# A decoder layer on one core: self-attention parts in 2 bytes, bias rows of the experts loaded earlier, and two prologue steps in another order

## The chip, the core and the metric

The kernel runs on one core of a Trainium2 chip. It is one program for one decoder layer, launched once. The metric is the device time of one execution in microseconds (us); lower is better. The core has five engines that run side by side, each taking its own instructions in order: PE (matrix products and transposes, which are also products, with an identity), DVE (vector work), ACT (functions of one operand, copies with a scale), POOL (small work, some transfers) and SP (which issues nearly all transfers). They wait for each other through semaphores. PE, DVE and ACT share PSUM, in which every product lands; the rest of the data is in SBUF.

## What is computed

The input `x` is 2048 rows of 256. The layer adds three things in turn: self-attention over all 2048 rows with queries and keys from one vector `q`, cross-attention in 4 heads of 64 over a context of 1601 rows under a mask, and a feed-forward part in which each row goes to one of 4 experts (256 to 1024 to 256). The parts that the change touches:

```python
def _layernorm(x, axis=-1, eps=1e-05):
    m = jnp.mean(x, axis=axis, keepdims=True)
    v = jnp.var(x, axis=axis, keepdims=True)
    return (x - m) / jnp.sqrt(v + eps)

def _L0_attn_ref(hidden_states, Wq, bq, Wv, bv, anomaly_matrix):
    input_norm = jnp.linalg.norm(hidden_states, axis=-1, keepdims=True)
    scaled = hidden_states / (input_norm + 1e-09)
    q = jnp.einsum('bsh,oh->bso', scaled, Wq) + bq
    v = jnp.einsum('bsh,oh->bso', scaled, Wv) + bv
    tq = jnp.einsum('bsh,hk->bsk', q, anomaly_matrix)
    scores = jnp.einsum('bsh,bth->bst', q, tq) / jnp.sqrt(jnp.float32(HIDDEN))
    probs = jax.nn.softmax(scores, axis=-1)
    ctx = jnp.einsum('bst,bth->bsh', probs, v)
    return ctx * input_norm
...
def _L0_ffn_ref(x, W1, b1, W2, b2, Wg, bg):
    gate_logits = jnp.einsum('bld,de->ble', x, Wg) + bg
    idx = jnp.argmax(jax.nn.softmax(gate_logits, axis=-1), axis=-1)
    h = jax.nn.gelu(jnp.einsum('bld,edf->belf', x, W1) + b1[None, :, None, :], approximate=False)
    y = jnp.einsum('belf,efd->beld', h, W2) + b2[None, :, None, :]
    return jnp.einsum('beld,ble->bld', y, jax.nn.one_hot(idx, N_EXPERTS, dtype=x.dtype))

x = x + _L0_attn_ref(_layernorm(x, axis=-1), ...)
x = x + _L0_xattn_ref(_layernorm(x, axis=-1), ctx_1024, mask_BxSxS2_bf1, ...)
x = x + _L0_ffn_ref(_layernorm(x, axis=-1), ...)
```

In the self-attention the rows of `scaled` have a length of at most one, since they are divided by their norm, and the probabilities before the division by their sum are at most one, since the greatest score of the row is taken off.

## The kernel before

**Two parts of a number.** PE takes 4-byte numbers in a form of less accuracy (`F32R`). So each operand is split into a high part, which ACT makes with a copy, and a low part, which DVE makes by subtraction (`low`, line 1358; line 1360 is its instruction), and each product is made three times: high by high, high by low, low by high (`three`, line 719, its products on line 724). The probabilities and values of the cross-attention are kept in 2 bytes (`F16`) already: there the values are scaled with `v_scale` so that their greatest is `V_TOP`.

**Prologue (0 to about 95 us).** SP loads `x` in four groups of 512 rows (`x_all`, lines 429 and 433), with the three weights of the self-attention (`w_raw`, line 431) behind the first group. DVE makes row statistics of a group (`statistics_pro`, lines 1366 to 1371), POOL takes two powers of them (lines 619 and 620), and DVE makes the norms and scales the rows (`scale_rows`, lines 1377 to 1387, with its result again in `x_all`). PE transposes the rows (line 748), ACT and DVE split them (`xt_pro`), and PE makes `q` (into `keys_self`, with the bias, lines 1163 and 1419), the values (`v_tmp` on line 1432, then `vals_self`) and `u`, which is `q` times the anomaly matrix (`u_out`, lines 1147 and 1399). The loop over the groups `g` on DVE is lines 1415 to 1458; it ends each group with a part of the context (`ctx_t`). `u` of a group goes to memory (line 447) once the context part of that group is there, and ACT writes the next group's `u` into the same buffer when that transfer has landed. Then follow keys and values of the cross-attention.

**Loop over 16 tiles of 128 rows.** `run_pipeline` (line 405) runs `body` for 18 steps: in step `j` the self-attention of tile `j`, the cross-attention of tile `j-1` and the end of the cross-attention and the routing of tile `j-2` are worked on together. The order on each engine is written out by hand in that engine's `body`. In the self part of a tile PE makes 2048 scores per row (line 724, tile `u_tile`), DVE their maximum, ACT the exponentials (`exp_self`, line 1310), PE transposes them in four pieces of 512 (`self_flip`, line 815), ACT and DVE split each piece into `ps_self` (`self_hi`, line 1220, and `self_lo`, line 1501), and PE multiplies it with `vals_self` (`self_values`, line 818): 12 products of 128 by 256 for a piece, 48 for a tile. `ps_self` has three buffers for the four pieces. DVE then divides by the sum and adds (`x1`, line 1619), with `norms` as a factor. In every step SP also loads a piece of the expert weights (`w_piece`), ACT and POOL split it, and SP writes both parts to memory (`w1_dram`, `w2_dram`). POOL sends a tile's finished rows to their expert's region by an indirect transfer (line 683), and its next work on the record (line 643) and, behind that, the mask of the next tile (line 654) wait for its landing.

**Behind the loop.** When the last self scores are made, SP loads the split expert weights (`w1s`, 8 transfers of 1024 KB, line 535), then the bias rows `b1_row` and `b2_row`, broadcast to all partitions (lines 550 and 551, 2.5 MB), and later `w2s` (line 540). These tiles lie in SBUF where tiles of the loop lay (`ffn`, line 128, and `keep`, line 146, begin at one address). Then 19 blocks of 128 rows go through their experts, from about 686 us to the end.

## Time and profile before

| | us |
|---|---|
| median of 3 runs | 823.52 (822.39 to 825.96) |
| the profiled execution: its own time | 824.94 |
| its span, first to last instruction | 823.0 |

In the span PE is busy 92%, DVE 76%, ACT 56% and POOL 20%. A busy PE is not PE at its peak: products are pipelined, and a row's length holds the time of its way through the array, so that how close two products start tells more than their length. By stage:

| stage | us | PE busy | DVE busy | granted clock | share of DMA |
|---|---|---|---|---|---|
| prologue, groups 0 and 1 | 22 to 49 | 22.84 of 27 | 25.91 | 1.00 | 0.17 |
| prologue, keys and values of the cross-attention | 66 to 95 | 27.36 of 29 | 17.77 | 0.94 | 0.15 |
| tile 0 | 95 to 116 | 16.78 of 21 | 7.60 | 0.84 | 0.45 |
| tiles in full pipeline | 116 to 600 | 477.38 of 484 | 404.73 | 1.00 | 0.26 |
| end of the loop | 600 to 642 | 35.36 of 42 | 31.87 | 0.92 | 0.82 |
| experts | 686 to 823 | 128.72 of 137 | 91.67 | 1.00 | 0.11 |

The granted clock is the share of full speed (2.4 GHz) that PE was given; its two levels are 1.2 and 2.4 GHz. In the rows below `PEld` is the loading of PE's stationary operand, a name ahead of `<-` is what is written, and the number in brackets is how long the engine stood idle before the instruction, with what ended it.

### The profile page before, as it was taken

How to read it: one execution, taken by the hardware profiler on the slowest of the kernel's cores; microseconds unless marked ns; L12 is line 12 of the kernel's file. 1: busy time of each engine (PE TensorE's matmuls, PEld its weight loads, DVE VectorE, ACT ScalarE, POOL GpSimd, SP SyncE). 2: the span in 40 equal slices, each digit the busy share in tenths (PEclk: the TensorE clock that was granted, in tenths of full speed). 3: DMA queues.
4: the chain of work that ended last, by engine and by line, in shares of the span. 5: the costliest groups of instructions: out<-in, count | busy, mean ns of one | idle time of the engine just before them, and what ended most of it. 6: DMA issues, size and time to landing. Idle time of an engine off the chain costs nothing. (4 is left out here: it accounts for less than half of the span.)

```text
span 823.0 us, 19881 instructions
## 1 busy us (share of the span) xinstructions
PE 760.4 (92%) x6226; PEld 686.0 (83%) x6227; DVE 629.1 (76%) x1608; ACT 457.3 (56%) x930; POOL 165.5 (20%) x254
## 2 busy tenths in 40 slices
PE   3878889999999999999999999999997768999996
PEld 2768779899898898988988889899895657999996
DVE  4983746797898888888889888888886754777773
ACT  2554536666766667666666666666664612444342
POOL 3100121212303123031230312303212011222221
PEclk9999989999999999999999999999999959999999
DMA  6233233213233131231312314213189290111110
GB/s 218 72 106 108 64 131 121 102 33 109 61 112 106 38 111 62 97 106 38 123 61 85 106 38 131 76 62 106 39 288 368 88 335 27 37 41 39 39 33 15
DMA packets 51146, 80.94 MB, mean 98 GB/s; under 512 B 4894, under 2 KB 29216, under 8 KB 50976
## 3 DMA queue, kind: packets, MB, share of 16 engines
q1 hardware_dynamic: 49232, 75.63, 27.2%
q0 software_dynamic: 1872, 4.76, 1.6%
q8 instruction: 24, 0.39, 0.2%
q14 instruction: 18, 0.15, 0.1%
HBM read 45.60 MB, written 35.18 MB: 98 GB/s over the span
## 5 line engine op out<-in xcount | busy, mean ns | idle before, releaser
L1135 ACT ACTIVATE ps_cross<-flip 128x512 f16<-128x512 f32 (+1 forms) x256 | 124.8, 515 | 110.4 <-PE flip L847 89.3
L1360 DVE TENSOR_TENSOR ps_cross<-flip,ps_cross 128x512 f16<-128x512 f32 (+1 forms) x256 | 145.0, 584 | 29.4 <-ACT ps_cross L1135 28.5
L1321 ACT ACTIVATE exp_cross<-exp_cross,xneg 128x1024 f32<-128x1024 f32 (+1 forms) x128 | 122.7, 960 | 28.0 <-DVE xneg L1520 28.0
L847 PE MATMUL flip<-ident,exp_cross 128*128 128x128 f32 (+1 forms) x832 | 130.9, 280 | 6.7 <-DVE ps_cross L1360 3.6
L836 PE MATMUL scores<-keys_cross,qt 128*128 128x402 f32 x512 | 126.8, 369 | 4.9 <-DVE xneg L1520 3.1
L847 PEld LDWEIGHTS flip<-ident,exp_cross 128*128 128x128 f32 (+1 forms) x832 | 95.2, 142 | 14.2 <-DVE ps_cross L1360 5.1
L724 PE MATMUL scores<-keys_self,u_tile 128*128 128x512 f32 x384 | 102.2, 403 | 4.3 <-issue 2.4
L823 PE MATMUL flip<-vals_self,ps_self 128*128 128x256 f32 x768 | 104.1, 290 | 0.0
L858 PE MATMUL cross_out<-vals_cross,ps_cross 128*128 128x128 f16 (+1 forms) x832 | 100.6, 222 | 0.2 <-DVE ps_cross L1360 0.2
L823 PEld LDWEIGHTS flip<-vals_self,ps_self 128*128 128x128 f32 x768 | 97.2, 195 | 0.0
L860 PE MATMUL cross_out<-vals_cross,ps_cross 128*128 128x64 f16 (+1 forms) x832 | 94.0, 194 | 0.0
L858 PEld LDWEIGHTS cross_out<-vals_cross,ps_cross 128*128 128x128 f16 (+1 forms) x832 | 75.2, 100 | 20.6 <-issue 14.7
L836 PEld LDWEIGHTS scores<-keys_cross,qt 128*128 128x128 f32 x512 | 86.3, 191 | 5.6 <-DVE xneg L1520 3.3
L724 PEld LDWEIGHTS scores<-keys_self,u_tile 128*128 128x128 f32 x384 | 67.7, 188 | 17.0 <-issue 3.2
L860 PEld LDWEIGHTS cross_out<-vals_cross,ps_cross 128*128 128x128 f16 (+1 forms) x832 | 74.0, 99 | 1.0
L1520 DVE CUSTOM_DVE_ANT_0 exp_cross<-scores,mask_bias,xneg 128x804 f32<-128x804 f32 x64 | 67.5, 1055 | 6.8 <-PE scores L836 3.8
L1520 DVE CUSTOM_DVE_ANT_0 exp_cross<-scores,mask_bias 128x804 f32<-128x804 f32 x64 | 63.2, 987 | 6.7 <-POOL mask_bias L654 2.6
L724 PE MATMUL scores<-w1s,xt_f 128*128 x228 | 57.9, 402 | 0.1
L1126 PE MATMUL cross_out<-w2s,ht 128*128 x456 | 56.7, 280 | 1.2 <-DVE ht L1360 1.2
L1126 PEld LDWEIGHTS cross_out<-w2s,ht 128*128 128x128 f32 x456 | 53.6, 188 | 1.5 <-issue 1.4
L1507 DVE TENSOR_REDUCE smax<-scores 128x1 f32<-128x512 f32 x64 | 42.9, 686 | 12.3 <-PE scores L724 10.4
L1360 DVE TENSOR_TENSOR ps_self<-flip,ps_self 128x512 fp32r<-128x512 f32 x64 | 43.7, 684 | 8.8 <-ACT ps_self L1135 8.7
(199 smaller groups left out, 1210.4 us busy)
## 6 DMA issues: line engine op xcount, KB each, us to landing
rows_dram<-pads SPq DMA_DIRECT2D x17, 520.0 KB, 4.0
w_piece<-W SPq DMA_DIRECT2D x32, 256.0 KB, 2.9
w_dram<-w_high SPq DMA_DIRECT2D x32, 256.0 KB, 2.3
w_dram<-w_piece SPq DMA_DIRECT2D x32, 256.0 KB, 2.7
w1s<-w_dram SPq DMA_DIRECT2D x8, 1024.0 KB, 12.4
w2s<-w_dram SPq DMA_DIRECT2D x8, 1024.0 KB, 12.5
u_dram<-u_out SPq DMA_DIRECT2D x4, 1024.0 KB, 5.9
u_tile<-u_dram SPq DMA_DIRECT2D x16, 256.0 KB, 2.7
```

The source lines that it names most:

```text
L724: mm = pe.matmul(out, lhs(a, c), rhs(b, c), start=(n == 0 and first), stop=(n == 3 * C - 1 and last))
L823: mm = pe.matmul(self_out[:, 0:D], ps_self[:, g % 3, a, n * P:(n + 1) * P], vals_self[:, m, b, :], start=(m == 0 and a == 0 and b == 0), s ...
L836: mm = pe.matmul(scores[:, n, 0:KB], qt[:, h, :], keys_cross[:, part, h, n * KB:(n + 1) * KB], start=(part == 0), stop=(part == 1))
L847: tr = pe.transpose(flip[0:rows, bank(use), n * P:(n + 1) * P], exp_cross[:, h % 2, m * P:m * P + rows], ident[:, :])
L858: pe.matmul(cross_out[:, h * P:(h + 1) * P], ps_cross[0:rows, g, 0, n * P:(n + 1) * P], vals_cross[0:rows, m, h, :, :], start=(m == 0), st ...
L860: mm = pe.matmul(cross_out[:, h * P:h * P + HD], ps_cross[0:rows, g, 1, n * P:(n + 1) * P], vals_cross[0:rows, m, h, 0, :], start=False, s ...
L1126: mm = pe.matmul(cross_out[:, 0:D], ht[:, a, f, :], w2s[:, bass.ds(off2 + (p * FC + f) * D, D)], start=(f == 0 and a == 0 and p == 0), sto ...
L1135: return act.activation(out, in_, ACT.Copy, **kw)
L1321: act.activation(exp_cross[:, h % 2, cols], exp_cross[:, h % 2, cols], ACT.Exp, bias=xneg[:, h % 2, 1:2], scale=-1.0, accum_out=xden[:, ha ...
L1360: return dve.tensor_tensor(out, full, hi, ALU.subtract)
L1507: dve.tensor_reduce(smax[:, n:n + 1], scores[:, n, :], AX.X, ALU.max).then_inc(max_part, 1)
L1520: dve.tensor_tensor_reduce(exp_cross[:, h % 2, cols].rearrange("p (n s) -> p n s", n=2), scores[:, 2 * half:2 * half + 2, 0:KB], mask_bias ...
```

## The change

It has three parts, and their helpers.

**Self parts in 2 bytes.** `vals_self` and `ps_self` become `F16`. The values are multiplied by `self_scale[:, 0:1]` on ACT (high part) and in one instruction with the subtraction on DVE (low part); the probabilities by the constant `P_TOP` in the same places. `ps_self` gets four buffers, one for each piece. The scale comes from a bound of the values: DVE sums the squares of `Wv`, PE adds them over partitions (one product with one column), POOL takes the root, DVE adds the greatest `|bv|`. The reciprocals go into `self_scale`, and once, behind the prologue's other work, into `norms`. `exp_self` and `ps_self` move into the room that `vals_self` gives up.

**b1 and b2 loaded in tile 0.** The two bias rows are loaded behind the first expert weight piece and no longer behind `w1s`; they get a place in SBUF of their own.

**Order on DVE in the prologue.** The statistics of group 1 and the scaling of group 0's rows come ahead of the low parts of the weights, and the scaling of group 1 ahead of the third of them. PE's first transposes wait for each tile of rows and no longer for all four.

DVE at the start of the prologue, before (the names are as above; `BN_STATS`, `BN_AGGR` and `var_eps` are the statistics, `norms` to `x_all` the scaling):

```order
L1366 BN_STATS stats_pro<-x_all 128x6 x4
L1369 BN_AGGR mv_pro<-stats_pro 128x2 x4
L1371 TENSOR_SCALAR var_eps<-mv_pro 128x4
L1360 TENSOR_TENSOR w_self<-w_raw,w_self 128x512
L1377 SCALAR_TENSOR_TENSOR norms<-rstd_pro,std_pro 128x4
L1380 TENSOR_SCALAR norm_eps<-norms 128x4
L1382 RECIPROCAL norm_inv<-norm_eps 128x4
L1384 TENSOR_TENSOR row_scale<-norm_inv,rstd_pro 128x4
L1387 TENSOR_SCALAR x_all<-x_all,mv_pro,row_scale 128x256 x4
L1360 TENSOR_TENSOR w_self<-w_raw,w_self 128x512
L1360 TENSOR_TENSOR xt_pro<-flip,xt_pro 128x512 x2
L1366 BN_STATS stats_pro<-x_all 128x6 x4
```

and after:

```order
L1385 BN_STATS stats_pro<-x_all 128x6 x4
L1388 BN_AGGR mv_pro<-stats_pro 128x2 x4
L1390 TENSOR_SCALAR var_eps<-mv_pro 128x4
L1385 BN_STATS stats_pro<-x_all 128x6 x4
L1388 BN_AGGR mv_pro<-stats_pro 128x2 x4
L1390 TENSOR_SCALAR var_eps<-mv_pro 128x4
L1396 SCALAR_TENSOR_TENSOR norms<-rstd_pro,std_pro 128x4
L1399 TENSOR_SCALAR norm_eps<-norms 128x4
L1401 RECIPROCAL norm_inv<-norm_eps 128x4
L1403 TENSOR_TENSOR row_scale<-norm_inv,rstd_pro 128x4
L1406 TENSOR_SCALAR x_all<-x_all,mv_pro,row_scale 128x256 x4
L1379 TENSOR_TENSOR w_self<-w_raw,w_self 128x512 x2
```

The statistics stand twice in a row now, the scaling behind both, and the first two low parts of the weights behind that.

DVE in group 0 behind the first `q`, before:

```order
L1419 SCALAR_TENSOR_TENSOR keys_self<-scores,bq_col,keys_self 128x512 x2
L1360 TENSOR_TENSOR xt_pro<-flip,xt_pro 128x512 x2
L1366 BN_STATS stats_pro<-x_all 128x6 x4
L1369 BN_AGGR mv_pro<-stats_pro 128x2 x4
L1371 TENSOR_SCALAR var_eps<-mv_pro 128x4
L1432 TENSOR_TENSOR v_tmp<-scores,bv_row 128x256 x2
L1360 TENSOR_TENSOR vals_self<-v_tmp,vals_self 128x256 x2
```

and after (`v_bound` holds the bound, `self_scale` the scale):

```order
L1442 SCALAR_TENSOR_TENSOR keys_self<-scores,bq_col,keys_self 128x512 x2
L1447 COPY v_bound<-cross_out 128x1
L1379 TENSOR_TENSOR xt_pro<-flip,xt_pro 128x512 x2
L1385 BN_STATS stats_pro<-x_all 128x6 x4
L1388 BN_AGGR mv_pro<-stats_pro 128x2 x4
L1390 TENSOR_SCALAR var_eps<-mv_pro 128x4
L1453 TENSOR_REDUCE v_bound<-bv_row 128x1
L1456 TENSOR_TENSOR v_bound<-v_bound 128x1
L1458 TENSOR_SCALAR v_bound<-v_bound 128x1
L1460 RECIPROCAL self_scale<-v_bound 128x1
L1461 TENSOR_SCALAR self_scale<-v_bound 128x1
L1469 TENSOR_TENSOR v_tmp<-scores,bv_row 128x256 x2
```

The copy behind `keys_self` and the last five rows are new; the first `v_tmp` of the prologue follows behind them.

SP around the first tile, after, where nothing stood between `w_piece` and `u_tile` before:

```order
L478 DMA mask_tile<-mask 128x1601
L485 DMA w_piece<-W 128x512
L486 DMA w_piece<-W 128x2x256
L510 DMA b_row<-b 128x4096
L511 DMA b_row<-b 128x1024
L472 DMA u_tile<-u_dram 128x512
L491 DMA w_dram<-w_high 128x512
```

and behind the loop before, where `w2s` now follows `w1s`:

```order
L492 DMA rows_dram<-pads 128x4x260 x2
L535 DMA w1s<-w_dram 128x2x1024 x8
L550 DMA b_row<-b 128x4096
L551 DMA b_row<-b 128x1024
L540 DMA w2s<-w_dram 128x4x512 x8
```

The two `b_row` transfers went from the second place to the first.

```diff
+SELF_TOP = 16384.0
+P_TOP = 16384.0
...
-    b1_row = sb("b1_row", [P, E * DF], F32, ffn)
-    b2_row = sb("b2_row", [P, E * D], F32, ffn)
...
-    vals_self = sb("vals_self", [P, T, 2, D], F32R, keep)
+    vals_self = sb("vals_self", [P, T, 2, D], F16, keep)
+    exp_self = sb("exp_self", [P, N], F32, keep)
+    ps_self = sb("ps_self", [P, 4, 2, 512], F16, keep)
...
-    exp_self = sb("exp_self", [P, N], F32, loop)
-    ps_self = sb("ps_self", [P, 3, 2, 512], F32R, loop)
...
+    b1_row = sb("b1_row", [P, E * DF], F32, loop)
+    b2_row = sb("b2_row", [P, E * D], F32, loop)
...
         load_piece(0)
+        sp.dma_start(b1_row[:, :], bass.AP(io["b1"].tensor, 0, [[0, P], [1, E * DF]])).then_inc(b_loaded, 16)
+        sp.dma_start(b2_row[:, :], bass.AP(io["b2"].tensor, 0, [[0, P], [1, E * D]])).then_inc(b_loaded, 16)
         sp.wait_ge(padding_set, 4)
...
         load_w1(3)
-        sp.dma_start(b1_row[:, :], bass.AP(io["b1"].tensor, 0, [[0, P], [1, E * DF]])).then_inc(b_loaded, 16)
-        sp.dma_start(b2_row[:, :], bass.AP(io["b2"].tensor, 0, [[0, P], [1, E * D]])).then_inc(b_loaded, 16)
         sp.wait_ge(cross_scores_ready, 8 * T)
...
         for g in range(4):
+            if g == 2:
+                pool.wait_ge(bound_step, 3)
+                pool.tensor_tensor(v_bound[:, 2:3], v_bound[:, 1:2], plus_half[:, 0:1], ALU.pow).then_inc(bound_rooted, 1)
             cols = slice(4 * g, 4 * g + 4)
...
                     pe.wait_ge(u_lo_ready, C * (g - 1) + o + 1)
+                if g == 0 and o == 1:
+                    pe.wait_ge(bound_step, 3)
                 out = self_out if o == 0 else cross_out
...
             for c in range(C):
-                pe.wait_ge(rows_scaled, 4 * (g + 1))
                 if g:
+                    pe.wait_ge(rows_scaled, 4 * (g + 1))
                     pe.wait_ge(pro_xt_lo, C * (g - 1) + c + 1)
                 for n in range(4):
+                    if g == 0:
+                        pe.wait_ge(rows_scaled, n + 1)
                     tr = pe.transpose(flip[:, c, n * P:(n + 1) * P], x_all[:, 4 * g + n, c * P:(c + 1) * P], ident[:, :])
...
                       lambda b, c: xt_pro[:, g % 2, b, c, :]).then_inc(pro_q_ready, 1)
+            if g == 0:
+                pe.wait_ge(bound_step, 2)
+                pe.matmul(cross_out[:, 0:1], ones[:, :], bound16[:, :], start=True, stop=True).then_inc(bound_summed, 1)
             if g < GROUPS - 1:
...
                 for a, b in ((0, 0), (0, 1), (1, 0)):
-                    mm = pe.matmul(self_out[:, 0:D], ps_self[:, g % 3, a, n * P:(n + 1) * P], vals_self[:, m, b, :],
+                    mm = pe.matmul(self_out[:, 0:D], ps_self[:, g, a, n * P:(n + 1) * P], vals_self[:, m, b, :],
                                    start=(m == 0 and a == 0 and b == 0), stop=(m == T - 1 and a == 1))
...
                 act.wait_ge(pro_v_biased, 4 * g + n + 1)
-                copy(vals_self[:, 4 * g + n, 0, :], v_tmp[:, n % 2, :]).then_inc(pro_v_hi, 1)
+                act.wait_ge(self_scale_step, 2)
+                act.activation(vals_self[:, 4 * g + n, 0, :], v_tmp[:, n % 2, :], ACT.Copy,
+                               scale=self_scale[:, 0:1]).then_inc(pro_v_hi, 1)
             u_hi(g)
...
             act.wait_ge(self_flipped, 4 * j + g + 1)
-            if g == 3:
-                act.wait_ge(self_p_used, 4 * j + 1)
-            elif k >= 1:
-                act.wait_ge(self_p_used, 4 * j if g == 0 else 4 * j + g - 3)
-            copy(ps_self[:, g % 3, 0, :], flip[:, bank(("s", g)), :]).then_inc(self_p_hi, 1)
+            if k >= 1:
+                act.wait_ge(self_p_used, 4 * j + g - 3)
+            copy(ps_self[:, g, 0, :], flip[:, bank(("s", g)), :], scale=P_TOP).then_inc(self_p_hi, 1)
...
         statistics_pro(0)
+        statistics_pro(1)
+        scale_rows(0)
         for n in range(3):
-            if n == 1:
-                scale_rows(0)
             dve.wait_ge(self_w_hi, n + 1)
...
                 xt_lo_pro(0)
-                statistics_pro(1)
-        scale_rows(1)
+                dve.tensor_tensor_reduce(v_tmp[:, :, :].rearrange("p c n -> p (c n)"), w_raw[:, 1, :, :].rearrange("p c n -> p (c n)"),
+                                         w_raw[:, 1, :, :].rearrange("p c n -> p (c n)"), 1.0, 0.0, ALU.mult, ALU.add,
+                                         v_bound[:, 0:1]).then_inc(bound_step, 1)
+                scale_rows(1)
+                dve.wait_ge(bound_step, 1)
+                dve.tensor_scalar(bound16[:, :], v_bound[:, 0:1], 1.02, None, ALU.mult).then_inc(bound_step, 1)
         dve.wait_ge(biases_loaded, 64)
...
                                          op1=ALU.subtract).then_inc(pro_q_lo, 1)
+            if g == 0:
+                dve.wait_ge(bound_summed, 1)
+                dve.tensor_copy(v_bound[:, 1:2], cross_out[:, 0:1]).then_inc(bound_step, 1)
             if g < GROUPS - 1:
...
                 statistics_pro(g + 2)
+            if g == 0:
+                dve.tensor_reduce(v_bound[:, 3:4], bv_row[:, :], AX.X, ALU.max, apply_absolute_value=True).then_inc(bound_step, 1)
+                dve.wait_ge(bound_step, 4)
+                dve.wait_ge(bound_rooted, 1)
+                dve.tensor_tensor(v_bound[:, 4:5], v_bound[:, 2:3], v_bound[:, 3:4], ALU.add).then_inc(bound_step, 1)
+                dve.wait_ge(bound_step, 5)
+                dve.tensor_scalar(v_bound[:, 5:6], v_bound[:, 4:5], 1e-30, 1.0 / SELF_TOP, ALU.max, ALU.mult).then_inc(bound_step, 1)
+                dve.wait_ge(bound_step, 6)
+                dve.reciprocal(self_scale[:, 0:1], v_bound[:, 5:6]).then_inc(self_scale_step, 1)
+                dve.tensor_scalar(self_scale[:, 1:2], v_bound[:, 5:6], 1.0 / P_TOP, None, ALU.mult).then_inc(self_scale_step, 1)
+                dve.wait_ge(self_scale_step, 2)
             for n in range(4):
...
                         dve.wait_ge(pro_v_biased, 4 * g + m + 1)
-                        low(vals_self[:, 4 * g + m, 1, :], v_tmp[:, m % 2, :],
-                            vals_self[:, 4 * g + m, 0, :].bitcast(F32)).then_inc(pro_v_lo, 1)
+                        dve.scalar_tensor_tensor(out=vals_self[:, 4 * g + m, 1, :], in0=v_tmp[:, m % 2, :], scalar=self_scale[:, 0:1],
+                                                 in1=vals_self[:, 4 * g + m, 0, :], op0=ALU.mult,
+                                                 op1=ALU.subtract).then_inc(pro_v_lo, 1)
             if g < GROUPS - 2:
...
                                                  op1=ALU.subtract).then_inc(cross_v_lo, 1)
+        dve.wait_ge(norm_step, 16)
+        dve.tensor_scalar(norms[:, :], norms[:, :], self_scale[:, 1:2], None, ALU.mult).then_inc(norm_step, 1)
+        dve.wait_ge(norm_step, 17)
         dve.wait_ge(cross_v_lo, MC)
...
             dve.wait_ge(self_p_hi, 4 * j + g + 1)
-            low(ps_self[:, g % 3, 1, :], flip[:, bank(("s", g)), :], ps_self[:, g % 3, 0, :].bitcast(F32)).then_inc(self_p_lo, 1)
+            dve.scalar_tensor_tensor(out=ps_self[:, g, 1, :], in0=flip[:, bank(("s", g)), :], scalar=P_TOP,
+                                     in1=ps_self[:, g, 0, :], op0=ALU.mult, op1=ALU.subtract).then_inc(self_p_lo, 1)
```

## Rows read from the trace of the kernel before

**Rows 1.** Windows of the core: busy us by engine, granted clock, DMA share, GB/s

```profile
116.00:600.00 484.00, 477.38 (x4278) 431.74 (x4276) 404.73 (x1038) 316.47 (x650) 106.44 (x141) 1.00 0.26 84
```

**Rows 2.** Timeline of DVE, prologue: start, length, line, operation, count, idle before

```profile
4.35 1.41 DVE L1366 BATCH_NORM_STATS2 stats_pro<-x_all 128x6 f32<-128x256 f32 x4 [3.41 <-DMA x_all<-x]
...
6.20 0.17 DVE L1371 TENSOR_SCALAR var_eps<-mv_pro 128x4 f32<-128x4 f32 x1
...
8.84 0.69 DVE L1360 TENSOR_TENSOR w_self<-w_raw,w_self 128x512 fp32r<-128x512 f32 x1 [2.47 <-ACT w_self L1135]
...
10.26 1.38 DVE L1387 TENSOR_SCALAR x_all<-x_all,mv_pro,row_scale 128x256 f32<-128x256 f32 x4
...
21.59 1.41 DVE L1419 SCALAR_TENSOR_TENSOR keys_self<-scores,bq_col,keys_self 128x512 fp32r<-128x512 f32 x2
...
26.19 0.75 DVE L1432 TENSOR_TENSOR v_tmp<-scores,bv_row 128x256 f32<-128x256 f32 x2
...
47.62 0.98 DVE L1360 TENSOR_TENSOR ctx_t<-ctx_raw,ctx_t 128x804 fp32r<-128x804 f32 x1
```

**Rows 3.** Issues of line 433 (x_all after its first group)

```profile
L433 SPq DMA_DIRECT2D x_all<-x x3: 469/507/537, 2.9 to 3.9; - x3
DMA to landing us min/median/max: 6.8/7.8/8.7
```

**Rows 4.** Timeline of PE in the prologue, first product

```profile
15.22 5.19 PE L724 MATMUL scores<-xt_pro,w_self 128*128 128x512 f32 x12 [1.50 <-DVE xt_pro L1360]
```

**Rows 5.** Timeline of ACT in the prologue, u of group 2

```profile
55.01 0.60 ACT L1147 ACTIVATE u_out<-flip 128x512 fp32r<-128x512 f32 x1 [1.20 <-DMA u_dram<-u_out]
```

**Rows 6.** Groups by line and shape: busy us, mean ns, idle before

```profile
L1360 DVE TENSOR_TENSOR vals_self<-v_tmp,vals_self 128x256 fp32r<-128x256 f32 x16 | 6.1, 422 | 1.2 <-ACT vals_self L1135 1.1
...
L1485 DVE SCALAR_TENSOR_TENSOR vals_cross<-v_f,v_scale,vals_cross 128x256 f16<-128x256 f32 x13 | 5.8, 478 | 0.0
...
L1135 ACT ACTIVATE vals_self<-v_tmp 128x256 fp32r<-128x256 f32 x16 | 6.0, 418 | 17.3 <-DVE v_tmp L1432 17.3
...
L1199 ACT ACTIVATE vals_cross<-v_f,v_scale 128x256 f16<-128x256 f32 x13 | 6.0, 502 | 0.1
...
L1399 DVE SCALAR_TENSOR_TENSOR u_out<-flip,u_out 128x512 fp32r<-128x512 f32 x4 | 2.8, 688 | 4.0 <-ACT u_out L1147 4.0
```

**Rows 7.** Timeline of PE: self values of one tile, cross values

```profile
404.62 3.04 PE L823 MATMUL flip<-vals_self,ps_self 128*128 128x256 f32 x24
...
407.50 1.04 PE L847 MATMUL flip<-ident,exp_cross 128*128 128x128 f32 x8
...
628.49 0.22 PE L858 MATMUL cross_out<-vals_cross,ps_cross 128*128 128x128 f16 x1
...
629.09 0.22 PE L858 MATMUL cross_out<-vals_cross,ps_cross 128*128 128x128 f16 x1
```

**Rows 8.** Timelines of DVE and PE in the tile of rows 7

```profile
399.84 0.69 DVE L1360 TENSOR_TENSOR ps_self<-flip,ps_self 128x512 fp32r<-128x512 f32 x1
...
400.58 0.65 PE L815 MATMUL flip<-ident,exp_self 128*128 128x128 f32 x4
...
407.94 0.48 DVE L1619 SCALAR_TENSOR_TENSOR x<-flip,scoef,x_tile 128x256 f32<-128x256 f32 x1 [0.87 <-PE flip L823]
```

**Rows 9.** Timelines of POOL and DVE behind the last tile's self part

```profile
624.53 1.08 POOL L683 DMA_INDIRECT rows_dram<-record,dest_i  x1 [1.10 <-DVE dest_i L1710]
...
631.65 0.40 POOL L643 COPY record<-x_old 128x256 f32<-128x256 f32 x1 [6.04 <-issue]
...
634.42 0.99 DVE L1520 CUSTOM_DVE_ANT_0 exp_cross<-scores,mask_bias 128x804 f32<-128x804 f32 x1 [2.58 <-POOL mask_bias L654]
```

**Rows 10.** A window behind the last tile, as rows 1

```profile
630.00:635.00 5.00, 3.06 (x36) 2.56 (x34) 1.86 (x3) 1.28 (x3) 2.33 (x3) 1.00 1.00 420
```

**Rows 11.** DMA issues: queue, count, median us to landing

```profile
rows_dram<-record,dest_i POOLq DMA_INDIRECT x16, 2.7
```

**Rows 12.** Timeline of ACT in tile 0

```profile
101.53 1.06 ACT L1135 ACTIVATE w_high<-w_piece 128x1024 fp32r<-128x1024 f32 x1 [6.07 <-DMA w_piece<-W]
```

More of the change, by code:

```diff
@@ L162, in emit @@
     v_tmp = sb("v_tmp", [P, 2, D], F32, pro)
+    v_bound = sb("v_bound", [P, 6], F32, pro)
+    bound16 = sb("bound16", [P, 1], BF16, pro)
     stats_pro = sb("stats_pro", [P, T, 6], F32, pro)
@@ L261, in emit @@
     pro_v_hi = sem("pro_v_hi")
+    bound_step = sem("bound_step")
+    bound_summed = sem("bound_summed")
+    bound_rooted = sem("bound_rooted")
+    self_scale_step = sem("self_scale_step")
     pro_v_lo = sem("pro_v_lo")
```

1 line of the change is left out of this document (added).

## The prediction, written before the changed kernel was run

> **What bounds the kernel now.** I read three views: the windows by stage, then the timelines of the engines where a stage has a wait, then the groups by shape for the length of one instruction. In the windows the reader is to see that from 116 to 600 us PE is busy 477.38 of 484 us and DVE 404.73 [rows 1]: the tiles are PE's, with DVE close behind. Inside a tile the two hand the lead to each other. The fourth piece's transposes start at 400.58, just when DVE's low part of the third piece ends (399.84 + 0.69 = 400.53), so there PE waits for DVE; at 407.94 DVE starts `x1` after 0.87 us of idling for PE's self values [rows 8], so there DVE waits for PE. A shorter product counts between these two points, and not ahead of the first. In the prologue DVE is without idle time from the first `keys_self` at 21.59 to the context part of group 1, which ends at 47.62 + 0.98 = 48.60 [rows 2]; behind it ACT waits for the store of `u`, still 1.20 us at 55.01 [rows 5], and that store is issued only behind this context part. So what DVE gets more to do up to 48.6 moves the end of the prologue one for one. Behind the loop DVE idles 2.58 us at 634.42 for the mask, which POOL makes behind line 643, and POOL waited 6.04 us there for its transfer to land [rows 9], in a stretch in which the DMA share is 1.00 at 420 GB/s [rows 10].
>
> **The self products in 2 bytes.** One tile's third and fourth pieces are 24 products from 404.62 to the next operation at 407.50: 2.88 / 24 = 0.120 us each [rows 7]. No row has a 2-byte product of 256 columns. The nearest are the cross values, pairs of 128 and 64 columns: from 628.49 to 629.09 seven pairs [rows 7], 0.60 / 7 = 0.086 us for 192 columns, so 0.114 for 256 by proportion. The other end is 256 columns at 2.4 GHz with nothing around them, 0.107. I take 0.112, near the row, since a product of 256 columns has half the starts of two of 128; the gain is 0.008 each (0.006 to 0.013). Of 48 a tile the first 12 lie ahead of the wait for DVE, so 36 count: 36 x 0.008 = 0.29 us a tile. Tile 0 has no cross-attention beside it and runs in part at the lower clock, where 256 columns need 0.213 us either way; I leave it out. 15 tiles x 0.29 = 4.3 us (36 x 0.006 x 15 = 3.2; with all 48 in 16 tiles at 0.013, 10.0). What covers the first 12: nothing is gained there, the wait at 400.58 only grows.
>
> DVE's and ACT's side of it in a tile: `self_lo` becomes a scalar-tensor-tensor with a constant. That form with a constant, from PSUM, 128x512, takes 688 ns [rows 6], the subtraction of now 0.69 us [rows 8]: nothing. With a scalar per partition 128x256 takes 478 instead of 422 ns [rows 6], 56 more; taken as the other end. ACT's copy gets a constant scale: nothing. The fourth buffer takes away a wait that never ended last, since the fourth piece's transposes stand behind the first self values in PE's order.
>
> **The bias rows.** They are 2.5 MB: 2.56 / 420 = 6.1 us of the full DMA [rows 10]. Behind the loop the indirect transfer starts at 624.53 + 1.08 = 625.6 and POOL goes on at 631.65 [rows 9]: 6.0 us, against a median of 2.7 from issue [rows 11]. The full stretch ends near 634.5; without the rows near 628.4. Then the transfer lands between 627.2 (alone) and 629.4; with 629.2, POOL is 2.4 us earlier. DVE can use at most 2.58, since ahead of that it works. I take 2.4 us (0 to 2.6). What is late next is DVE's own low parts, at 631.8, and the rest follows one for one, since everything to the experts hangs on this tile's cross-attention.
>
> The Trainium skill, "DMA: Bandwidth & Descriptors", section "Queues, rings and completion order", says that each DMA engine takes turns between the queues that have work, packet by packet. By that the indirect transfer doesn't wait for all that SP has queued, only shares with it while any is left, and a shorter queue helps only from its end on; this is a rival, below.
>
> In tile 0 the rows go behind `w_piece`, for which ACT waits 6.07 us until 101.53 [rows 12], and ahead of the second `u_tile`, which then lands 6.1 us later and isn't needed before the next tile, at about 116. I cost that at 0; the other end, should `w_piece` be held up by all of it, is 6.1 us.
>
> **The prologue.** (a) Group 1's statistics now wait for its rows: issued at 2.9, landed 6.8 later [rows 3], 9.7. Their work is as long as group 0's, 4.35 to 6.37, 2.0 us [rows 2]: 11.7. DVE's idle 2.47 us ahead of 8.84 [rows 2] hid this time before, but the wait is longer. Four small operations (0.8) and the scaling (1.38) end at 13.9, where 10.26 + 1.38 = 11.64 stood [rows 2]: 2.2 later. (b) PE's first product, at 15.22 [rows 4], follows through transposes, ACT and DVE, but the low part that stood between is out of the way and the transposes start row by row: about 16.8, 1.6 later. (c) Its 12 products took 5.19 us, 0.43 each [rows 4], the lower level; they would end at 22.0 if all stay there. If the clock rises at the same moment as before, about when they ended at 20.4, the rest runs at twice the speed and they end near 21.1. I take that. (d) The scaling of group 1 stands ahead of `keys_self` now as before, but done by 19.5. The second `keys_self` is then held by PE and ACT: 22.6, where 21.59 + 1.41 = 23.0 stood [rows 2]. 0.4 gained. (e) New on DVE up to the first `v_tmp` (26.19 [rows 2]): a copy, a reduction over 256 elements (0.4) and four operations on one column that wait on each other (0.2 each): 0.1 + 0.4 + 0.8 = 1.2 with what overlaps. POOL's root and PE's one-column product end before they are asked for. (f) The values: DVE's low part 56 ns more, ACT's high part 502 - 418 = 84 more [rows 6], and both are in one chain for a pair: 2 x 0.056 + 0.084 = 0.2 a pair, 0.4 a group. Groups 0 and 1 count, 0.8; in groups 2 and 3 it is covered by the wait for the store [rows 5], and would cost 0.8 more if that cover were gone. Sum at 48.6: -0.4 + 1.2 + 0.8 = +1.6 us (from -0.5, if PE gets its full clock before its first product, to +3.3, if it gets it one stretch later). (g) Scaling `norms` ahead of the prologue's end delays the first `w_piece`, for which ACT waits [rows 12]: +0.2.
>
> **The sum.** -4.3 - 2.4 + 1.6 + 0.2 = -4.9 us. The profiled execution took 824.94 us, of which its span is 823.0; 824.94 - 4.9 = 820.0. The median of the runs is 1.4 lower, so 823.52 - 4.9 = **818.6 us**. The unknowns of the terms put this case itself at 816 to 821.5.
>
> **The rivals.**
> 1. *PE isn't let go in the tiles.* DVE is busy 404.73 of 484 [rows 1] and holds PE at one point of the tile already; if another wait takes the 0.29 us, only the other terms stay: -2.4 + 1.8 = -0.6, 822.9. For it speaks that point [rows 8], against it the 0.87 us that DVE idles for just these products.
> 2. *More comes off.* All 48 count, at 0.109 or 0.107: 48 x 0.012 x 15 = 8.6; -8.6 - 2.4 + 1.8 = -9.2, 814.3. For it: the wait for DVE moves too if DVE's chain starts earlier in each tile. Against: only 36 stand behind it.
> 3. *The queue's length was not it.* The indirect transfer is slow as long as SP's queue has anything, it lands at 631 all the same, and the mask stays late: -4.3 + 1.8 = -2.5, 821.0. This is what the DMA rule above would do here. For it: 6.0 us with some 9 us still queued [rows 9, 10].
> 4. *The bias rows hold up tile 0.* SP's transfers share the DMA, `w_piece` lands with the 2.5 MB and not ahead of them, and ACT's exponentials of tile 0 stand behind `w_piece` [rows 12]: +6.1, so -4.9 + 6.1 = +1.2, 824.7. It decides once `w_piece` lands over 4.9 us late. Against it: it is issued first.
> 5. *The scalar form costs DVE.* With 56 ns more for each of the four low parts, and DVE then leading in the tile, the loop gains nothing and loses 4 x 0.056 x 15 = 3.4: 3.4 - 2.4 + 1.8 = +2.8, **826.3, slower than before**. It decides from about 10 ns more each, where DVE's wait at 407.94 would go. Against it: the row with a constant, 688 ns [rows 6].
>
> **How the numbers follow.** A measurement of this kernel tells some 0.5% from no change, 4.1 us: faster is below 819.4, slower above 827.6. The forecast's case gets 0.46 (0.33 below 819.4, 0.13 above), rival 1 0.15, rival 2 0.18, rival 3 0.10 (0.01 of it below), rival 4 0.05, rival 5 0.06 (of these two together 0.06 beyond 827.6). Faster 0.33 + 0.18 + 0.01 = 0.52, slower 0.06, same 0.42. The range leaves out the far half of rival 2 and most of 4 and 5: 812.5 to 824.5.
>
> **What would show it.** The loop: self products 0.112 us apart, `x1` of DVE with less idle time ahead of it, the 484 us of the tiles [rows 1] falling by 0.3 for each tile. Behind the loop: POOL's line of the record copy waiting under 4 us, DVE's idle ahead of the first cross maximum of the last tile near nothing. The prologue: the first scaled rows near 12.5, the first `v_tmp` near 27, the context part of group 1 ending near 50.2. Wrong would be: `w_piece` of tile 0 landing over 5 us after its issue, low parts over 0.70 us, or a granted clock that falls in other places than in tile 0 and behind the loop, which I can't foresee and which is worth a microsecond or two either way.

## The result: no faster, and where the three terms went

| | us | ratio to before, 95% interval |
|---|---|---|
| before, median of 20 runs | 822.68 (821.25 to 825.96) | |
| changed, median of 20 runs | 825.88 (822.70 to 829.08) | 1.003 (1.002 to 1.0041) |
| predicted | 818.6 (812.5 to 824.5) | |
| changed, measured again, 12 runs | 825.37 beside 824.20 before | 1.0007 (0.9987 to 1.0027) |

The forecast was 4.9 us faster. In the first measurement the kernel is 3.2 us slower; in the second it can't be told from the kernel before. The profiled execution of the changed kernel took 825.85 us, its span 824.1. I took a second trace of both kernels, because one execution differs from the next by some us. A stage begins at the start of a tile's first self score, of the experts' first product or of the first product of their 19th block:

| stage, us | before, two traces | changed, two traces | difference of the means | predicted |
|---|---|---|---|---|
| prologue | 95.45, 95.43 | 96.94, 97.88 | +2.0 | +1.8 |
| tile 0 | 20.02, 19.90 | 19.64, 19.44 | -0.4 | 0 |
| tile 1 | 30.94, 29.84 | 33.41, 33.38 | **+3.0** | -0.3 |
| tiles 2 to 14 | 440.93, 440.85 | 437.06, 437.09 | -3.8 | -3.8 |
| tile 15 to the experts | 100.78, 98.53 | 101.19, 100.41 | **+1.1** | -2.7 |
| 18 expert blocks | 118.26, 118.24 | 119.11, 119.10 | **+0.9** | 0 |
| the rest | 16.63, 16.63 | 16.72, 16.63 | 0 | 0 |
| span | 823.02, 819.42 | 824.07, 823.93 | +2.8 | -4.9 (with rounding) |

The prologue and tiles 2 to 14 came as forecast, the prologue in part by luck, as shown below. Three stages did not: they lie 3.3, 3.8 and 0.9 us above their forecasts. With tile 0 at 0.4 below and the prologue at 0.2 above, that is the 7.7 us between -4.9 and +2.8, but for rounding. Tiles 2 to 14 and the expert blocks repeat within 0.1 us from trace to trace; tile 15 to the experts differs by 2.3 us between the two traces of the kernel before, so its +1.1 is not sure, but it is not -2.7.

**The tiles.** The window of the full pipeline in the changed kernel, which answers to [rows 1]:

```profile
116.00:600.00 484.00, 472.59 (x4288) 416.26 (x4286) 405.18 (x1038) 316.84 (x652) 106.61 (x141) 0.99 0.27 88
```

DVE's busy time is the same (404.73 before), PE's is 4.8 us less. In the timelines of PE and DVE of the tile of [rows 7, 8]:

```profile
402.28 0.66 PE L834 MATMUL flip<-ident,exp_self 128*128 128x128 f32 x4 [0.34 <-DVE ps_self L1544]
...
406.21 2.79 PE L842 MATMUL flip<-vals_self,ps_self 128*128 128x256 f16 x24
...
408.84 1.04 PE L866 MATMUL flip<-ident,exp_cross 128*128 128x128 f32 x8
...
409.28 0.48 DVE L1661 SCALAR_TENSOR_TENSOR x<-flip,scoef,x_tile 128x256 f32<-128x256 f32 x1 [0.51 <-PE flip L842]
```

The 24 products from 406.21 to 408.84 take 0.110 us each, 0.120 before. At 402.28 PE now waits 0.34 us for DVE's low part: what the first products gain is lost there. At 409.28 DVE waits 0.51 us for the rest, 0.87 before.

**Tile 0 and tile 1.** First the same three rows of the kernel before (padding with its KB and median us to landing, POOL's first low part, ACT's second piece), then those of the changed kernel with the timelines of ACT, POOL, SP, ACT and PE, then a window of its tile 1:

```profile
rows_dram<-pads POOLq DMA_DIRECT2D x4, 130.0 KB, 3.7
...
107.52 2.37 POOL L664 TENSOR_TENSOR w_piece<-w_piece,w_high 128x1024 fp32r<-128x1024 f32 x1 [7.48 <-issue]
...
120.07 1.07 ACT L1135 ACTIVATE w_high<-w_piece 128x1024 fp32r<-128x1024 f32 x1 [0.76 <-DMA w_piece<-W]
```

```profile
b_row<-b SPq DMA_DIRECT2D x1, 2048.0 KB, 10.5
...
rows_dram<-pads POOLq DMA_DIRECT2D x4, 130.0 KB, 8.3
```

```profile
103.73 1.06 ACT L1154 ACTIVATE w_high<-w_piece 128x1024 fp32r<-128x1024 f32 x1 [6.78 <-DMA w_piece<-W]
...
112.73 2.34 POOL L676 TENSOR_TENSOR w_piece<-w_piece,w_high 128x1024 fp32r<-128x1024 f32 x1 [11.05 <-issue]
...
115.15 0.34 SPq L491 DMA_DIRECT2D w_dram<-w_high  x1
...
119.33 0.34 SPq L485 DMA_DIRECT2D w_piece<-W  x1
...
123.46 1.06 ACT L1154 ACTIVATE w_high<-w_piece 128x1024 fp32r<-128x1024 f32 x1 [2.94 <-DMA w_piece<-W]
...
125.39 0.63 PE L897 MATMUL flip<-ident,qs 128*128 128x128 f32 x4 [1.81 <-DVE qs L1379]
```

```profile
126.40:133.00 6.60, 5.11 (x19) 4.90 (x20) 2.63 (x5) 3.64 (x7) 2.13 (x1) 0.50 0.54 198
```

This is a chain that I hadn't drawn. POOL sends four blocks of padding in tile 0; with the bias rows in the same DMA they land 8.3 us after issue (3.7 before). POOL's low part of the first weight piece starts at 112.73 (107.52 before), SP's stores and with them the second piece's load follow, ACT waits 2.94 us for that piece (0.76 before), and ACT's high part of the queries stands behind it, so PE idles 1.81 us. Behind the idling the granted clock is 0.50 for 6.8 us; of the two traces of the kernel before, one has 3.4 us of it in tile 1 and one has none.

One link of this chain is not in the program: POOL's low part is made to wait for ACT's high part (done at 104.79 here) and for DVE's maximum of the scores (done earlier), not for the padding. That the late padding holds it is tested below by runs.

**Behind the loop**, as [rows 9, 11]: timelines of POOL and DVE, and the record's transfer.

```profile
623.87 1.08 POOL L695 DMA_INDIRECT rows_dram<-record,dest_i  x1 [1.10 <-DVE dest_i L1752]
...
630.39 0.40 POOL L655 COPY record<-x_old 128x256 f32<-128x256 f32 x1 [5.45 <-issue]
...
633.17 1.00 DVE L1562 CUSTOM_DVE_ANT_0 exp_cross<-scores,mask_bias 128x804 f32<-128x804 f32 x1 [1.97 <-POOL mask_bias L666]
```

```profile
rows_dram<-record,dest_i POOLq DMA_INDIRECT x1, 6.4
```

The rows are out of the queue, and the transfer still takes 6.4 us (7.0 before, where the typical one takes 2.7). POOL waits 5.45 us and not under 4. In the second trace of the kernel before, with the rows in the queue, it is even less:

```profile
rows_dram<-record,dest_i POOLq DMA_INDIRECT x1, 6.2
...
632.26 1.00 DVE L1520 CUSTOM_DVE_ANT_0 exp_cross<-scores,mask_bias 128x804 f32<-128x804 f32 x1 [1.76 <-POOL mask_bias L654]
```

**The experts.** Timeline of PE in a block of the kernel before, then in two blocks of the changed kernel:

```profile
729.81 2.98 PE L1126 MATMUL cross_out<-w2s,ht 128*128 x24
```

```profile
730.13 3.07 PE L1145 MATMUL cross_out<-w2s,ht 128*128 x24
...
736.86 2.99 PE L1145 MATMUL cross_out<-w2s,ht 128*128 x24
```

Blocks now last 6.725 and 6.648 us in turn, 6.633 each before. The difference lies in the 24 products with `w2s`: most start 0.118 us apart in every second block, and 0.113 in the others and before.

### The profile page after: what moved, and what is told of

Its sections match the earlier page's. It is cut to its first block and busy times, and to the rows that moved or that the text cites. A ratio compares the mean times of both kernels' runs of the same rounds, so it can differ in the third digit from the quotient of the medians.

```text
span 824.1 us, 19912 instructions
## 1 busy us (share of the span) xinstructions
PE 754.7 (92%) x6227; PEld 667.6 (81%) x6228; DVE 633.0 (77%) x1618; ACT 458.5 (56%) x930; POOL 166.1 (20%) x255
## 5 line engine op out<-in xcount | busy, mean ns | idle before, releaser
L1379 DVE TENSOR_TENSOR ps_cross<-flip,ps_cross 128x512 f16<-128x512 f32 (+1 forms) x256 | 144.9, 584 | 30.5 <-ACT ps_cross L1154 29.6
L842 PE MATMUL flip<-vals_self,ps_self 128*128 128x256 f16 x768 | 93.0, 275 | 0.0
L842 PEld LDWEIGHTS flip<-vals_self,ps_self 128*128 128x128 f16 x768 | 73.4, 99 | 9.6 <-issue 0.3
L1544 DVE SCALAR_TENSOR_TENSOR ps_self<-flip,ps_self 128x512 f16<-128x512 f32 x64 | 43.8, 685 | 9.5 <-ACT ps_self L1154 9.5
```

Source lines behind the costliest of these rows:

```text
L842: mm = pe.matmul(self_out[:, 0:D], ps_self[:, g, a, n * P:(n + 1) * P], vals_self[:, m, b, :], start=(m == 0 and a == 0 and b == 0), stop= ...
L1379: return dve.tensor_tensor(out, full, hi, ALU.subtract)
L1544: dve.scalar_tensor_tensor(out=ps_self[:, g, 1, :], in0=flip[:, bank(("s", g)), :], scalar=P_TOP, in1=ps_self[:, g, 0, :], op0=ALU.mult, o ...
```

## Experiments

Twelve runs were made, on three chips, two of them the kernel before and the changed kernel once more. Each ratio is against the kernel before on the same chip; three runs have one time and no ratio. Where a trace is read, I go by stages.

**The bias rows out of tile 0.** Theory A: they cost tile 1 its 3 us. Theory B: it was the clock alone.

```diff
         load_piece(0)
-        sp.dma_start(b1_row ...); sp.dma_start(b2_row ...)
...
                 if k >= 1:
                     pad_block(j)
                 else:
                     first_pads()
+                if k == 2:
+                    sp.dma_start(b1_row ...); sp.dma_start(b2_row ...)
```

> The changed kernel with one edit: the two bias rows are loaded in tile 2, behind its stores, and not in tile 0. Theory A (the rows hold up tile 0): they share the DMA with the padding that POOL sends in tile 0, POOL's first low part of a weight piece starts behind that padding (112.73 us instead of 107.52), the stores of SP and the second weight piece follow, and ACT and PE of tile 1 wait. Then here the first low part starts some 10 us behind the end of the prologue again (near 109), tile 1 lasts 31 us and not 33.4, and the time is 2.5 to 3 us below the changed kernel's, near 823.1. Theory B (tile 1 is longer by the lower clock alone, which fell there by chance or through the shorter products): tile 1 stays near 33.4 us and the time near 825.9.

Measured: 822.71 us, ratio 0.9982 (0.9963 to 1.0001). Transfers in tile 0, POOL and ACT, and a window of tile 1:

```profile
rows_dram<-pads POOLq DMA_DIRECT2D x4, 130.0 KB, 3.5
```

```profile
107.86 2.33 POOL L677 TENSOR_TENSOR w_piece<-w_piece,w_high 128x1024 fp32r<-128x1024 f32 x1 [7.48 <-issue]
...
119.89 1.06 ACT L1155 ACTIVATE w_high<-w_piece 128x1024 fp32r<-128x1024 f32 x1 [0.91 <-DMA w_piece<-W]
```

```profile
115.10:144.40 29.30, 26.80 (x219) 23.10 (x218) 20.75 (x44) 16.84 (x33) 5.05 (x5) 1.00 0.39 125
```

Tile 1 lasts 29.4 us, at a clock of 1.00. Theory A holds. How much of the price is the lower clock is not settled. Of the twelve traces other than the changed kernel's two, seven have no lower clock in tile 1 and take 29.3 to 30.0 us for it, five have 3.4 us of it and take 30.5 to 31.6. So it also falls without the long wait, as in the run with a gap in SBUF (below), where ACT waits 0.94 us and PE, after an idle of 1.87 us that every trace has at this place, is busy throughout the stretch:

```profile
121.12 1.06 ACT L1156 ACTIVATE w_high<-w_piece 128x1024 fp32r<-128x1024 f32 x1 [0.94 <-DMA w_piece<-W]
```

```profile
125.90:129.30 3.40, 3.40 (x15) 3.27 (x14) 1.70 (x3) 1.80 (x4) 0.77 (x1) 0.50 0.51 191
```

Only the changed kernel's two traces have 6.8 us of it, and their 33.4 us lie 1.8 to 4.1 us above tile 1 of the other twelve. The next run loads the rows behind `w1s` again:

```diff
         load_w1(2)
         load_w1(3)
+        sp.dma_start(b1_row ...); sp.dma_start(b2_row ...)
```

> The changed kernel with the two bias rows loaded behind w1s again, as before (their place in SBUF stays the new one). Theory A: tile 0 and tile 1 as in the run with the rows in tile 2. What the rows cost behind the loop is then the difference of the two runs. My prediction put it at 2.4 us (825.5 here). The rival (the indirect transfer is slow as long as SP's queue holds anything, with or without the rows) has it at 0.6 to 0.9, as the two traces so far show for the record copy: 823.9 here. Theory B: 825.9 and above. If the 0.05 us that each expert block takes longer now hang on the place of the bias rows in SBUF, they stay in both runs; if on the time of loading, they go here.

Measured: 822.06 us, 0.9986 (0.9966 to 1.0006), tile 1 again 29.4 us, and from tile 15 to the experts 101.07 us against 100.77 with the rows in tile 2. So the rows behind the loop cost 0.3 us in these two traces, less than two traces of one kernel differ there, and nothing that the medians show; it is not 2.4. The expert blocks took 119.0 us here too, so it isn't the time of loading that slows them.

**What in tile 0 is held up.** Rows in tile 0 as in the changed kernel, POOL's padding moved behind its other work of that tile:

```diff
-        for n in range(E):
-            pool.dma_start(rows_dram[SPARE + n * P:SPARE + (n + 1) * P, :], pads[:, :])...
...
                 pool.tensor_tensor(rs1[:, 1:2], rs1[:, 0:1], minus_half[:, 0:1], ALU.pow)...
+            if k == 0:
+                for n in range(E):
+                    pool.dma_start(rows_dram[SPARE + n * P:SPARE + (n + 1) * P, :], pads[:, :])...
```

> The changed kernel with the bias rows in tile 0, but POOL sends its four transfers of padding at the end of its part of tile 0 and not ahead of it. This tells what in tile 0 is held up. Theory A1 (POOL's first low part waits for POOL's own padding): it starts within 1.5 us of ACT's high part (at 104.8 in the changed kernel), so near 106 and not 112.7, the stores of SP follow near 108.5, tile 1 takes 31 us or less, and the time is 3 us or more below 825.9: 822.5 to 823. Theory A2 (the low part or the second weight piece is late because the DMA is full, not because of the padding): the low part still starts after 110 and the time stays near 825.9.

Measured: 822.89 us, 0.999 (0.9972 to 1.0007). POOL's timeline and a window in which the DMA still carries the rows:

```profile
105.65 2.34 POOL L673 TENSOR_TENSOR w_piece<-w_piece,w_high 128x1024 fp32r<-128x1024 f32 x1 [7.67 <-issue]
```

```profile
105.00:107.00 2.00, 1.44 (x8) 1.04 (x7) 0.69 (x1) 1.61 (x4) 1.35 (x1) 0.50 0.92 387
```

The low part runs while the DMA is 0.92 busy, so a full DMA doesn't hold it up by itself; padding that lands late does (A1). But it starts 2.4 us behind ACT and not the 1.5 I expected. POOL idles 7.2 to 8.5 us ahead of it in all traces but the two of the changed kernel (11.0 and 11.2). Part of that is the wait that the program asks for, for ACT's high part and DVE's maximum. Behind the later of these two the low part starts after 2.4 to 3.7 us with the padding moved, 3.8 to 6.2 with padding that lands early, and 7.9 and 8.3 in the changed kernel. What fills this time the profile doesn't say, so how late padding holds up POOL's next instruction stays open; that it does, these runs show. Rows in tile 2 and padding moved together:

> The kernel with the bias rows in tile 2 and POOL's padding at the end of tile 0. Theory: POOL's first low part follows ACT's high part directly (near 104.5; 107.9 with the rows in tile 2 alone), so that tile 1 has no wait left for the second weight piece, which was 0.8 us in the kernel before. Gain over the rows in tile 2 alone: 0.5 to 1.5 us, so near 821.5. Rival (what holds tile 1 is the clock and the first self scores, not the piece): the time is the same within 0.5 us.

Measured: 821.24 us, 0.9971 (0.9949 to 0.9992). Its low part starts at 106.40, 2.4 us behind ACT again, and tile 1 takes 29.3 us, as with the rows in tile 2 alone, so nothing more is gained in tile 1. The interval overlaps that of the rows alone.

**DVE's order in the prologue.** With the rows in tile 2, the order as in the kernel before, the reductions for the bound left in:

```diff
         statistics_pro(0)
-        statistics_pro(1)
-        scale_rows(0)
         for n in range(3):
+            if n == 1:
+                scale_rows(0)
...
                                          v_bound[:, 0:1]).then_inc(bound_step, 1)
-                scale_rows(1)
+                statistics_pro(1)
...
+        scale_rows(1)
```

> The kernel with the rows in tile 2, and with DVE's order in the prologue as before: statistics of group 1 behind the first low parts, rows of group 0 scaled behind the first low part of the weights, rows of group 1 behind the third. The reductions for the bound stay. My prediction: the new order gained 0.4 us at the second keys_self, so here the first v_tmp comes 0.4 to 1.0 us later (near 27.3, 26.59 in the changed kernel) and the time is 0.4 to 1.0 above the run with the new order. Rival: the start of the prologue is hidden behind the transfers of x, and the time is the same within 0.3 us. Second rival: waiting for group 1's rows costs more than the order gains, and the time is 0.5 to 1 us lower.

Measured: 822.01 us, 0.9987 (0.9967 to 1.0007): no difference in time. The first `v_tmp` starts at 26.33 against 25.57, as my prediction had it, but the granted clock also rose 0.7 us later in that execution (19.20 against 18.50 us), which explains as much. Undecided.

**The experts.** Once with an unused gap of 20 KB where the bias rows lay, once with `self_scale` 64 bytes wide:

```diff
     w2s = sb("w2s", [P, E * WE], F32R, ffn)
+    gap = sb("gap", [P, E * DF + E * D], F32, ffn)
```

> The kernel with the bias rows in tile 2, and with an unused gap of 20 KB per partition where the bias rows lay in SBUF, so that rows, xt_f, hidden and ht lie where they lay before (but for 8 bytes, the new self_scale). In the changed kernel every second expert block took 6.725 us against 6.633, its 24 products with w2s starting 0.118 us apart and not 0.113; 18 blocks took 119.1 us in all and 118.3 before. Theory (the place of the experts' operands in SBUF sets this): 118.3 us here. Rival (the code itself or the 8 bytes): 119.1 us.

```diff
-    self_scale = sb("self_scale", [P, 2], F32)
+    self_scale = sb("self_scale", [P, 16], F32)
```

> The kernel with the bias rows in tile 2, with self_scale made 64 bytes wide instead of 8, so that all later tiles lie at the same offset within 64 bytes as before. If the 8 bytes of self_scale made the experts' products slower, 18 blocks take 118.3 us here; if the move by 20 KB or the code did, 119.1.

Measured, each in one run: 18 blocks take 119.11 us with the gap, 119.74 with the 64 bytes, where nearly every block takes 6.73 us. The run with rows in tile 2 and padding moved has 119.64, with the same operands in the same places as its neighbour at 119.10. So neither the 20 KB nor the alignment alone brings back 118.3 (both together were not tried), and the place of the operands can't be all of it. The blocks settle in one of three rhythms, the same in both traces of a kernel where I have two, and what chooses it stays open. It wasn't tried with the code itself in other places.

**The kernels themselves once more.**

> The kernel before, a second trace, to tell what in a stage is the kernel's and what one execution's. Theory: the tiles 3 to 15 take 407.5 us again, the 18 expert blocks 118.3, the first POOL low part comes 12 us behind the start of tile 0 again; the stretches at the lower clock may lie elsewhere by up to 3.4 us, and tile 1 takes 29.4 to 31 us, as one such stretch falls into it or not.

> The changed kernel, a second trace and on the same chip as the two others. Theory: POOL's first low part some 16 us behind the start of tile 0 again (11 to 13 in all kernels without the rows in tile 0), tile 1 over 32 us, the tiles 3 to 15 404.0 us, and the time 0.4 to 0.5% above the kernel with the rows in tile 2.

Both as expected in the stages (table above); the changed kernel's time came out as 1.0007 (0.9987 to 1.0027) and not 0.4% to 0.5% above the kernels without rows in tile 0, which had 0.997 to 0.999 on their chips: it is 0.2% to 0.4%, and the intervals allow more and less.

**What held the record's transfer.** The rows didn't, so the next suspect in the queue is `w1s`. With the rows in tile 2, its second half waits for the last mask:

```diff
         sp.wait_ge(x1_ready, T)
+        sp.wait_ge(bias_ready, T)
         load_w1(2)
         load_w1(3)
```

> The kernel with the bias rows in tile 2, and with the second half of w1s (4 of its 8 transfers) held back until POOL has made the last tile's mask. The record's transfer behind the loop landed 7.0 us after issue with the rows in the queue behind w1s and 6.4 to 6.5 without them, against 2.7 in a tile. Theory (it shares the DMA with w1s, so the rows were never the ones in its way): here w1s's first half is done before 620, the transfer lands some 3 us after issue, POOL's record copy follows 3.5 us after the issue and not 6.5, and DVE's wait ahead of the last tile's first cross maximum goes; the end of the loop is up to 2.5 us shorter, the time 1 to 2.5 us below the run with the rows in tile 2 alone. Rival (the wait is POOL's own, it has nothing to do with the load on the DMA): still 6 us and the same time. A second rival: the mask comes earlier, but the lower clock or w2s, which is then queued behind the held-back half, takes the gain back before the first rows of the experts.

Measured: 817.95 us, 0.9936 (0.9914 to 0.9958). POOL and DVE, and the transfer:

```profile
618.38 1.08 POOL L697 DMA_INDIRECT rows_dram<-record,dest_i  x1 [1.10 <-DVE dest_i L1754]
...
621.24 0.40 POOL L657 COPY record<-x_old 128x256 f32<-128x256 f32 x1 [1.78 <-issue]
...
625.62 0.98 DVE L1564 CUSTOM_DVE_ANT_0 exp_cross<-scores,mask_bias 128x804 f32<-128x804 f32 x1
```

```profile
rows_dram<-record,dest_i POOLq DMA_INDIRECT x1, 2.7
```

It takes 2.7 us to landing, POOL goes on 2.9 us after the issue and not 6.5, and DVE no longer waits for the mask (its row has no bracket). The next record's transfer, which falls beside `w2s`, still takes 7.0 us. From tile 15 to the experts it is 97.6 us against 100.8 with the rows in tile 2 alone: a little more than my 2.5. Together with the moved padding:

> All three edits: the bias rows in tile 2, POOL's padding at the end of tile 0, the second half of w1s held back. Theory: the gains add: 0.5 to 1 us from the padding and 1 to 2.5 us from w1s, near 819.5 to 821 where the kernel before has 823.5; faster than both kernels by 0.3 to 0.6%. Rival: the experts' blocks fall into the slow rhythm (119.7 instead of 118.3 us) and the end of the loop doesn't move; 822.

Measured: 818.25 us, 0.9924 (0.99 to 0.9948). The profiled execution, the fastest of six, has a span of 812.7. This beats both kernels; the padding's share can't be told from zero. And the same hold in the kernel before:

```diff
         sp.wait_ge(x1_ready, T)
+        sp.wait_ge(bias_ready, T)
         load_w1(2)
         load_w1(3)
         sp.dma_start(b1_row ...)
```

> The kernel before with one edit: the second half of w1s, and with it the bias rows, is held back until POOL has made the last tile's mask. Holding w1s back gave 3 to 4 us on top of the changed kernel with the rows in tile 2. Theory (that gain is the transfer of the record beside w1s and has nothing to do with the change): the record lands some 2.7 us after issue here too, and the time is 2.5 to 4 us below the kernel before, ratio 0.995 to 0.997; the rows now fill the DMA from about 640 to 646 and are done before w2s. Rival (only with the rows out of the way does it pay, since w2s queues behind them): the same time as before within 1 us.

Measured: 821.57 us, 0.9975 (0.9957 to 0.9992); 2.7 us to landing here too. The hold pays without the change, by 2 us, which is less than the 2.5 to 4 that I expected. The 0.4% between 0.9975 and 0.9936 would be what the change is worth with the rows in another tile, but each of the two is uncertain by 0.2%, and they ran on different chips.

## Why the prediction was wrong, step by step

- **Self products: right.** 13 tiles gained 3.8 us, as forecast, by two sizes that were off the other way each. A product gained 0.010 us and not 0.008, and 0.29 / 0.010 makes 28 products that count and not 36, so the number was right by some luck. PE's new wait of 0.34 us at 402.28 takes the first pieces, and DVE gives up 0.36 us of its idling at `x1`, 0.07 more than the tile gets shorter. The scalar forms cost what their rows said: 685 and 484 ns, so rival 5 fell.
- **Bias rows in tile 0: the step that failed first.** I costed them at 0, with 6.1 us at the other end by way of `w_piece`, and rival 4 at +1.2 us in sum. `w_piece` was hardly touched: ACT waited 6.78 us for it and not 6.07, and it landed 4.7 us after its issue, so the sign that I had named, over 5 us, didn't show. I had followed SP's queue and not POOL's, whose padding goes out in the same 3 us. The price was 3.3 us in tile 1 (+3.0 for -0.3) by the means of two traces; between the changed kernel's ratios (1.003, 1.0007) and that with the rows in tile 2 (0.9982) lie 0.25 to 0.5%, 2 to 4 us.
- **Bias rows behind the loop: the step that failed next.** The 2.4 us took for granted that a shorter queue lands the transfer earlier. It was rival 3, at 0.10: the transfer is slow beside whatever SP has queued, and `w1s` was enough. The packets by queue in two windows of the changed kernel (packets, MB, share), 625 to 628 and 628 to 631 us:

```profile
q1 hardware_dynamic: 307, 1.20, 99.8%
...
q1 hardware_dynamic: 139, 0.50, 41.7%
q0 software_dynamic: 48, 0.13, 11.3%
```

  None of POOL's 48 packets (queue q0) moves in the first 3 us after the issue, which ends at 624.95. They don't wait for SP's queue (q1) to run out: in the run with the rows behind the loop they move, from 622.9 to 624.7, beside a q1 that is busy then and stays busy to 630 (99.5%):

```profile
q1 hardware_dynamic: 132, 0.67, 90.6%
q0 software_dynamic: 48, 0.13, 18.9%
```

  The first of them starts 4.3 to 4.4 us after the issue begins in all eleven traces with `w1s` in the queue, whether the rows are behind it or not, and 1.6 us after it in the three where SP's queue is empty. So the queue's length didn't matter, only that SP's transfers were under way. The Trainium skill, "DMA: Bandwidth & Descriptors", "Queues, rings and completion order", has the engines take turns between queues; that gave rival 3 its outcome. The trace shows both queues moving from the first packet on, but no turns in the 3 us ahead of it. Why is open.
- **Prologue: right in sum, +2.0 for +1.8, but by luck.** Ten traces have the changed prologue. In them tile 0 starts at 95.64 to 98.45 us, 0.2 to 3.0 later than in the kernel before, and the two in the table are 1.5 and 2.4 later; which it is goes mostly with the moment at which the clock first rose (last section). Timelines of DVE and PE, beside [rows 2, 4]:

```profile
8.63 1.41 DVE L1385 BATCH_NORM_STATS2 stats_pro<-x_all 128x6 f32<-128x256 f32 x4 [2.17 <-DMA x_all<-x]
...
11.40 1.38 DVE L1406 TENSOR_SCALAR x_all<-x_all,mv_pro,row_scale 128x256 f32<-128x256 f32 x4
...
15.67 5.23 PE L736 MATMUL scores<-xt_pro,w_self 128*128 128x512 f32 x12 [1.50 <-DVE xt_pro L1379]
...
26.59 0.76 DVE L1469 TENSOR_TENSOR v_tmp<-scores,bv_row 128x256 f32<-128x256 f32 x2
...
48.91 0.99 DVE L1379 TENSOR_TENSOR ctx_t<-ctx_raw,ctx_t 128x804 fp32r<-128x804 f32 x1
```

  Group 1's rows were there at 8.63 and not at 9.7, so the scaling ended at 12.8 and not 13.9; `v_tmp` was forecast near 27 and the context part's end near 50.2 (49.9). The bound's five operations cost the 1.0 us between the end of the second `keys_self` (22.41) and `v_tmp`: 4.18 us, 3.19 before.
- **The experts: a term that wasn't in the sum**, +0.9 us, cause open.

What is left of the change when the rows or the padding lie elsewhere is small: four kernels with the rows or the padding moved and the new order have 0.9971 to 0.999, and one of their four intervals lies clear of 1.

## What to carry to other kernels

A transfer that is moved out of a full stretch must be checked against every queue that is at work where it goes, those of the other engines too: here POOL's small padding, which nobody read, held up SP's stores by way of POOL's next instruction. And before a transfer is blamed for another's delay, take away its neighbours in turn: the 2.5 MB at the end of the queue cost nothing that could be told, the second half of the 8 MB ahead of them some 2 us in the kernel before and 3 in the changed one. A gain per product counts only behind the last point at which another engine hands over the lead: here some 28 of 48.

## What else the runs showed

An idle of PE may cost twice. In tile 1 the changed kernel's waits for the second piece came in both traces with a granted clock of 0.50 for 6.8 us; without them it was 3.4 us or none. That the wait is what prolonged it is likely and not shown. In the prologue the moment at which the clock first rises differs between executions, from 18.4 to 21.6 us, and with the changed prologue the start of tile 0 goes with it: 95.64 us where it rose at 18.50, 98.45 where it rose at 21.64. In the kernel before it mattered less: 95.29 at 18.42 and 95.45 at 19.98. That, and lower-clock stretches behind the loop that one trace has and the next has not (100.78 against 98.53 us for the kernel before), make one trace a poor judge of a change of 3 us; tiles 2 to 14 agree to 0.1 us.
